# A fused attention and FFN layer: q' loads, weight loads and x transposes put in another place of their queues

## What was changed

The loads of q' of tiles 0 and 1 move from behind the whole first stage to right behind the second group's store of q'. The x transposes on TensorE and the norm steps that feed them move between the matmuls. The eight pieces of w1, which had waited for pT, x2T and uT, wait for other events, in other numbers. A piece of w2 waits for those rows of the last context that read its space, no longer for all of it. Two more column blocks of the first FFN group come ahead of the last context. The second x2T also waits for the sixth piece of w2, and the router of the first group comes behind block 28 in place of 21.

```diff
@@ -345,16 +345,22 @@
         b = i if i < 6 else i - 6
         for c in range(HC):
             tok = am_part(i, 1, c, b, [free[b]] if c == 0 else ())
-        t = i - 4
-        if t == 0:
+        if i == 4:
+            norm_next()
             transpose_x(0)
+            am_out(i, 1, b, tok)
+        elif i == 5:
             norm_next()
+            norm_apply()
             am_out(i, 1, b, tok)
+            transpose_x(1)
+        elif i == 6:
+            am_out(i, 1, b, tok)
+            transpose_x(2)
+            transpose_x(3)
+            norm_next()
         else:
-            if t != 2:
-                norm_next()
             am_out(i, 1, b, tok)
-            transpose_x(t)
     t_amm = tok
 
 
@@ -371,6 +377,12 @@
     for t in range(NQT, NKT):
         fetch_x(t)
     t_rw = DG(rwb[:, :], rwr[:, :])
+
+    t_qt, t_s = {}, {}
+
+    def load_q(i):
+        t_qt[i] = DS(qt[i % 2][:, :], qs[i],
+                     [t_qs[i], t_s.get((i - 2, 3))])
 
 
     t_qs = [None] * NQT
@@ -415,7 +427,7 @@
         free[b] = A(lambda e: e.copy(o, bank[b]), [tok, t_qs[4], t_qs[8]])
         t_bm.append(free[b])
 
-    norm_at = {0: (0, 1, 2, 6), 1: (0, 3, 6), 3: (2, 4, 6)}
+    norm_at = {0: (0, 1, 2, 6), 1: (0, 3, 6), 3: (1, 3, 5, 7)}
     for g in range(NQG):
         toks = []
         for j in range(HC):
@@ -425,32 +437,34 @@
             if g == 2 and j == 0:
                 norm_apply()
             project_q(g, j, toks)
-            if j % 2 == 1 and g < 3:
-                transpose_x(4 * (g + 1) + j // 2)
+            for k, at_j in enumerate((1, 3, 5, 6) if g == 0
+                                     else (0, 2, 4, 6)):
+                if g < 3 and j == at_j:
+                    transpose_x(4 * (g + 1) + k)
         d = DS(qs[4 * g:4 * g + 4].rearrange("k p f -> p k f"),
                qst[g % 3][:, :].rearrange("p (k f) -> p k f", k=4), toks)
         for k in range(4):
             t_qs[4 * g + k] = d
+        if g == 1:
+            load_q(0)
+            load_q(1)
     for n in range(16):
-        if n in (1, 3, 5, 7, 9):
+        if n in (1, 3, 5, 7):
             norm_next()
-        elif n == 10:
+        elif n == 8:
             norm_apply()
         form_b(n)
     t_bmm = Q.now("tensor")
 
 
-    t_qt, t_xf = {}, {}
-    t_s, t_exp, t_cf, t_resc, t_pT = {}, {}, {}, {}, {}
+    t_xf = {}
+    t_exp, t_cf, t_resc, t_pT = {}, {}, {}, {}
+    t_rows = []
     t_ctx, t_ub, t_uT, t_out = {}, {}, {}, {}
     t_x2, t_x2s, t_xnb, t_xns = {}, {}, {}, {}
     t_rstd = {}
     pair_free = {}
     out_free = [free[6], free[7]]
-
-    def load_q(i):
-        t_qt[i] = DS(qt[i % 2][:, :], qs[i],
-                     [t_qs[i], t_s.get((i - 2, 3))])
 
     def load_x(i):
         t_xf[i] = DG(xf[i % 3][:, :], xo[i * 128:(i + 1) * 128, :],
@@ -526,7 +540,10 @@
                 tok = MM(bank[4 + hf], pT[p][:, kb * 128:(kb + 1) * 128],
                          xn[:, kb * H + hf * 512:kb * H + (hf + 1) * 512],
                          kb == 0, kb == NKT - 1, aft,
-                         kb == NKT - 1 and hf == 1)
+                         hf == 1 and (kb == NKT - 1 or
+                                      i == NQT - 1 and kb % 4 == 3))
+                if i == NQT - 1 and hf == 1 and kb % 4 == 3:
+                    t_rows.append(tok)
         t_ctx[i] = tok
 
     def copy_u(i):
@@ -616,7 +633,7 @@
     t_x2T, t_w1, t_w2, t_f1 = {}, [], [], {}
 
     def load_x2T(g):
-        war = [t_pT[NQT - 2 + g]] if g < 2 else [t_f1[(g - 2, NFC - 1)]]
+        war = [t_pT[NQT - 2 + g]] + t_w2[5:6] if g < 2 else [t_f1[(g - 2, NFC - 1)]]
         t_x2T[g] = DT(x2T[g % 2][:, :].rearrange("p (c t) -> p c t", t=512),
                       xns[g * 512:(g + 1) * 512, :],
                       [t_xns[4 * g + k] for k in range(4)] + war)
@@ -636,10 +653,8 @@
                     "p (c o) -> p c o", c=4),
                 w2[n * 512:(n + 1) * 512, :].rearrange("(c p) o -> p c o",
                                                        p=128),
-                [t_ctx[NQT - 1]]))
-
-    load_q(0)
-    load_q(1)
+                [t_rows[n]]))
+
     load_x(0)
     load_x(1)
     for c in range(4):
@@ -829,17 +844,16 @@
             t_ys[t].append(DS(y[t * 128:(t + 1) * 128, c], o[:, c],
                               [t_y[t]]))
 
-    load_w1(0, t_pT[NQT - 2])
-    load_w1(1, t_x2T[0])
-    load_w1(2, t_x2T[0])
+    for n, after in enumerate((None, t_pT[NQT - 2], t_pT[NQT - 2],
+                               t_x2T[0], t_x2T[0], t_x2T[0],
+                               t_pT[NQT - 1], t_pT[NQT - 1])):
+        load_w1(n, after)
     copy_u(NQT - 2)
     transpose_u(NQT - 2)
-    for n in range(3, 8):
-        load_w1(n, t_uT[NQT - 2])
     out_proj(NQT - 3)
     finish_a(NQT - 3)
     finish_b(NQT - 3)
-    for fc in range(4):
+    for fc in range(6):
         ffn1(0, fc)()
     context(NQT - 1)
     load_w2()
@@ -848,7 +862,7 @@
     out_proj(NQT - 2)
     finish_a(NQT - 2)
     finish_b(NQT - 2)
-    for fc in range(4, 16):
+    for fc in range(6, 16):
         ffn1(0, fc)()
     held = [ffn1(0, fc) for fc in (16, 17, 18)]
     out_proj(NQT - 1)
@@ -861,10 +875,11 @@
     for g in range(4):
         if g + 1 < 4:
             load_x2T(g + 1)
-        for fc in range(19 if g == 0 else 0, 22):
+        when = 29 if g == 0 else 22
+        for fc in range(19 if g == 0 else 0, when):
             ffn1(g, fc)()
         router(g)
-        for fc in range(22, NFC):
+        for fc in range(when, NFC):
             ffn1(g, fc)()
         load_x2r(4 * g)
         load_x2r(4 * g + 1)
```

## What the kernel has to compute

```python
def attn(x, W_qkv, W_out):          # x: (4, 4096, 1024)
    y = jnp.einsum('bsh,oh->bso', x, W_qkv).reshape(*x.shape, 3)
    q, k, v = (y[..., 0], y[..., 1], y[..., 2])
    scores = jnp.einsum('bqh,bkh->bqk', q, k) / np.sqrt(1024)
    attn = jax.nn.softmax(scores, axis=-1)
    ctx = jnp.einsum('bqk,bkh->bqh', attn, v)
    return jnp.einsum('bsh,oh->bso', ctx, W_out)

def ffn(x, router_w, w1, b1, w2, b2):
    router_probs = jax.nn.softmax(jnp.matmul(xt, router_w), axis=-1)
    top_k_probs, top_k_indices = jax.lax.top_k(router_probs, 2)
    top_k_probs = top_k_probs / jnp.sum(top_k_probs, axis=-1, keepdims=True)
    combine = jnp.einsum('tk,tke->te', top_k_probs, one_hot)
    expert_out = jnp.matmul(jax.nn.gelu(jnp.matmul(xt, w1) + b1), w2) + b2
    return expert_out * jnp.sum(combine, axis=-1, keepdims=True)

x = x + layernorm(attn(layernorm(x), W_qkv, W_out))
x = x + layernorm(ffn(layernorm(x), router_w, w1, b1, w2, b2))
```

## Baseline

| what | value |
| --- | --- |
| time, median of 3 runs (lowest to highest) | 1135.4 us (1132.52 to 1249.89) |
| time of the profiled execution | 1133.49 us |
| its span on the slowest core (all cores) | 1131.9 us (1118.7 to 1131.9) |
| TensorE busy in matmuls | 1073.1 us (95%) |
| VectorE, ScalarE, GpSimd busy | 342.6, 317.4, 95.6 us |
| chain that ended last: TensorE, DMA, SyncE's queue | 82%, 8%, 3% |
| stretch 108 to 158 us: TensorE busy, granted clock, DMA share | 37.00 us, 0.90, 1.09 |
| stretch 640 to 692 us: the same | 52.00 us, 1.00, 1.12 |
| stretch 692 to 761 us: the same | 54.12 us, 0.95, 1.01 |
| TensorE's wait for the router's VectorE part (rl), once | 1.9 us |

### Its profile

The page is one execution under the profiler, slowest core; times in us unless marked ns, Lnnn a source line. Parts: engine busy times, 40 slices in busy tenths (PEclk is TensorE's granted clock), DMA queues, the critical chain, the costliest instruction groups (busy, mean ns, idle before and its releaser), DMA issues.

```text
span 1131.9 us, 13916 instructions; the slowest of 8 cores (1118.7 to 1131.9 us)
## 1 busy us (share of the span) xinstructions
PE 1073.1 (95%) x5120; PEld 486.9 (43%) x5120; DVE 342.6 (30%) x705; ACT 317.4 (28%) x517; POOL 95.6 (8%) x169
## 2 busy tenths in 40 slices
PE   5899959999999999999999999879999999999996
PEld 2344424444444444444444444324444444444443
DVE  0653704333333334433333222004002300230033
ACT  0554412223223323333232322201440044014300
POOL 7230000000000000000000040000000000000000
PEclk9999979999999999999999999999999999999999
DMA  9999952234444433334347999983401130121012
GB/s 128 165 180 193 185 121 55 67 84 103 102 102 103 103 84 87 82 81 96 84 103 150 131 133 177 168 177 115 94 1 38 56 93 1 38 74 39 1 38 74
DMA packets 154834, 110.54 MB, mean 98 GB/s; under 512 B 119696, under 2 KB 129936, under 8 KB 154768
## 3 DMA queue, kind: packets, MB, share of 16 engines
q0 software_dynamic: 31120, 62.94, 28.5%
q1 hardware_dynamic: 123648, 46.72, 21.1%
HBM read 88.69 MB, written 25.17 MB: 101 GB/s over the span
## 4 chain that ended last, share of the span: by engine, by line
PE 82%; DMA 8%; SPq 3%; DVE 2%; issue 2%; ACT 1%; POOL 1%; another core or an unknown queue 1%; DVEq 0%; POOLq 0%; ACTq 0%
PE pAll L115 81%; DMA xns<-xnb 4%; SPq L111 2%; DMA wkb<-wk 2%; DMA uT<-ub 1%; POOL wkb L109 1%; ACT xnT L310 0%; DVE st L260 0%; PE pAll L119 0%; POOL wqb L109 0%; DVE st L262 0%; DMA qt<-qs 0%; DVE xn L277 0%; ACT pb L485 0%
## 5 line engine op out<-in xcount | busy, mean ns | idle before, releaser
L115 PE MATMUL pAll<-xnT,qt 128*128 128x512 bf16 x1024 | 227.6, 381 | 14.9 <-DMA qt<-qs 13.0
L115 PE MATMUL pAll<-x2T,w1b 128*128 128x512 bf16 x1024 | 222.9, 379 | 3.6 <-DVE rl L725 1.9
L115 PE MATMUL pAll<-xn,pT 128*128 128x512 bf16 x1024 | 223.6, 379 | 0.0
L115 PEld LDWEIGHTS pAll<-xnT,qt 128*128 128x128 bf16 x1024 | 100.5, 98 | 137.5 <-issue 18.2
L115 PEld LDWEIGHTS pAll<-x2T,w1b 128*128 128x128 bf16 x1024 | 99.6, 98 | 124.1 <-issue 5.6
L115 PEld LDWEIGHTS pAll<-xn,pT 128*128 128x128 bf16 x1024 | 100.2, 98 | 120.9
L479 DVE TENSOR_REDUCE nmx<-pAll 128x1 f32<-128x1024 f32 x64 | 78.2, 1223 | 212.0 <-PE pAll L115 212.0
L485 ACT ACTIVATE pb<-pAll,nmx 128x1024 bf16<-128x1024 f32 x64 | 71.3, 1114 | 188.1 <-DVE nmx L479 188.1
L115 PE MATMUL pAll<-w2b,h1b 128*128 128x512 bf16 x512 | 113.6, 379 | 7.7 <-DMA w2b<-w 7.7
L115 PE MATMUL pAll<-w2b,h1a 128*128 128x512 bf16 x512 | 115.9, 385 | 3.6 <-DMA w2b<-w 3.6
L822 ACT ACTIVATE x2r<-x2r,nm 128x1024 f32<-128x1024 f32 x15 | 17.2, 1148 | 225.5 <-DVE nm L820 225.5
(11 more groups left out here) (85 smaller groups left out, 590.2 us busy)
## 6 DMA issues: line engine op xcount, KB each, us to landing
xf<-xo POOLq DMA_DIRECT2D x16, 512.0 KB, 4.4
x2s<-xf POOLq DMA_DIRECT2D x16, 512.0 KB, 2.9
w1b<-w POOLq DMA_DIRECT2D x8, 1024.0 KB, 22.6
w2b<-w POOLq DMA_DIRECT2D x8, 1024.0 KB, 73.9
x2r<-x2s POOLq DMA_DIRECT2D x16, 512.0 KB, 4.4
y<-yt SPq DMA_DIRECT2D x15, 512.0 KB, 2.6
xn<-xo POOLq DMA_DIRECT2D x16, 256.0 KB, 30.6
xn<-xr POOLq DMA_DIRECT2D x16, 256.0 KB, 52.2
```

The lines of the kernel that those rows point to most:

```text
L115: e.matmul(o, l, m, start=f, stop=s), after, sig)
```

## Expected

TensorE, busy 1073.1 of 1131.9 us, sets the end, so closing its idle stretches is the gain. Terms for q', x transposes, w2, clock and router sum to 34 us; less a few for new waits, 1135 - 31 = 1104, range 1095 to 1119.

## Measured

Change in run time: -1.4%.

The changed kernel took 1117.07 us (median of 4 runs, lowest 1115.85) against 1133.96 us for the kernel before, measured beside it; the ratio is 0.9862, with a 95% interval of 0.9816 to 0.9908. So the change gained 15.6 us by the ratio, some 1.4% (16.9 us by the two medians). The forecast of 1104 us was on the right side, and the time lies inside its range of 1095 to 1119, by 2 us; but the gain is half of the 31 us that it named, and the likeliest class, faster by over 2%, did not come about.

The account below looks back on a forecast made before the run.

Parts of the forecast that it names:

- the likeliest class, faster by over 2%: Whole kernel: a time below 1112.7 us, given a chance of 0.75.
- the keys "by then done or nearly so": First scores: two chunks start at once; DMA transposes for the third and fourth are by then done or nearly so.
- The 1.5 us for the clock: After the q' wait: about 1.5 us from matmuls running slow when work resumes, added to the 13 us.
- the 453 ns against 379: Six matmuls after the q' wait took 453 ns each against the usual 379, cited beside the clock's 1.5 us.
- The x transposes, 4.5 us: First stage: x transposes moved one slot ahead of their consumer save about 4.5 of 5.2 us waited for copies.
- the q' term: First tile's scores: q' loaded some 65 us earlier removes TensorE's 13 us wait, plus about 1.5 for the clock.
- w2, 11 us and 2 for the clock: End of attention: w2 issued about 10 us earlier closes its wait, 11 us, plus 2 for the slow clock afterwards.
- The router's 2 us: End of attention: 2 us counted for the router.
- New waits, for which 3 us were left: Whole kernel: of the 34 us summed, a few were left for new waits, so 31 were forecast.
- The opposing case of the forecast: End of attention: early w1 delays uT and x2T some 40 us, all gain is lost, time near 1142 us.

Follow-up runs that it names:

- the end of attention alone: Kernel before with only the changed gates of w1, w2 and x2T, the six FFN blocks and the moved router: 1126.62 us against 1136.28, ratio 0.9921.

## Afterwards

### Why the prediction had the side right and the gain too large

**The main cause of the outcome.** The change gained 15.6 us by the ratio (0.9862; 1133.96 to 1117.07 us), half of the forecast's 31, because two things shortened and one of them ran into a second wait. The wait for w2 closed: the second product of the first FFN group fell from 69.9 to 55.3 us on the slowest core. In the first stage, where the forecast had 19 us, that core gained 4.1 and the median core 8.8, because the wait of 13.0 us for q' became one of 12.3 us (3.7 to 12.3 by core) for the last keys, and those were held up by three residual loads of 512 KB that GpSimd issues in the middle of the transposing DMAs. With these loads held until the keys had landed, and nothing else changed, the last ten transposes took 17.85 us of SyncE's queue instead of 28.19 on that core, TensorE waited at most 2.0 us for keys on any core, and the kernel took 1107.94 us, ratio 0.9762 to the kernel before: a gain of 27 us, where the forecast had 31.

Over the whole chip the two ends of the change gave about as much: the q' loads alone took the kernel before to 0.9915 of its time, a gain of 9.7 us, and the end of attention alone to 0.9921, a gain of 9.0 us. Their product, 0.984, lies within the interval of the whole change.

**The step that failed: the keys "by then done or nearly so".** The forecast let the first two chunks of scores start at once with q' there, and took it that the last two would find their transposed keys ready. So it counted the whole wait as that for q', 13 us plus 1.5 for the clock. The q' loads alone moved ahead gave 9.7 us (ratio 0.9915), and with them TensorE waited for keys on seven of eight cores, 1.1 to 8.1 us. Before, the transposes had left SyncE's queue at 153.56 and TensorE went on with q' at 157.83; the row of the longest wait names only the last of the things waited for, and the next stood right behind it. The forecast also took the keys' time as given. In the changed kernel TensorE could go on with them only at 154.2 to 163.1 us, by core, and the time of the kernel is that of the slowest core. The residual loads lay among the transposes before the change too, behind the wait for q'. So they show why so little of the 13 us came back; why the transposes left the queue 7.3 us later than before on the slowest core (on the others between 1.6 us earlier and 4.4 later) they do not show by themselves, and the runs leave that open.

The 1.5 us for the clock did not come back on this core either. Behind the wait for q' 48 matmuls had taken 12.34 us at a mean granted clock of 0.85, against 10.52 at full clock, so the size was about right; the 453 ns against 379 that the forecast leaned on are not alike, since 379 is the mean of records that overlap. Behind the wait for the keys a like stretch took 13.31 us, at 0.79.

**The x transposes, 4.5 us.** Their waits went, as forecast (5.2 us before, none of them in the changed kernel's list), and bm was begun 6.6 us earlier. But this end of the stage is set by the keys, whose chain does not run through TensorE: VectorE normalizes the last tile at 134.22 us where it had done so at 134.53. With the transposes and norm steps in their old places the rest of the change took 1115.25 us (ratio 0.9829), no slower than the whole. The gain was real on TensorE and was waited away. Adding it to the q' term was the mistake: both shorten the same path, and a third thing ends it. With the residual loads held it showed at one point, some 3.5 us at the end of the first scores in one profile of each kernel; the whole times, 1107.94 us with and 1108.32 without (ratios 0.9762 and 0.9790), do not tell the two apart.

**w2, 11 us and 2 for the clock.** Right in size. The waits for w2, 11.3 us on the slowest core and 3.0 to 14.0 by core, went on all cores, and the product was 14.7 us shorter on the slowest, the rest being the low clock behind the waits (sixteen matmuls had taken 6.23 us at 733.07, and 3.61 once the clock was back). It took less than the forecast counted on: w2 was issued 6.1 us earlier and not 10, the last five w1 pieces 7 to 15 and not 15 to 20. With w1 gated as before and the other gates as changed (and the residual loads held), waits for w2 of 2.3 to 6.8 us were left on seven cores, so the earlier w1 has a part in it; how the rest divides between the gates of w2 and the held second x2T was not run. The router's 2 us were right as well: its wait of 1.9 us is gone, and between the last output projections and the second product 3.9 us were gained, the two added blocks set aside.

**New waits, for which 3 us were left.** They took 6.6 us on the slowest core, from tile 1's scores to the last but one output projection: 1.4 for x2T, 3.2 for gelu, 1.7 in which sixteen matmuls took 5.30 us instead of 3.61, and 0.3 that no row accounts for. The opposing case of the forecast, x2T held up by w1, was there, but small: x2T kept SyncE's queue for 21.83 us instead of 4.21, and TensorE waited 1.4 us for it. With the residual loads held and w1 gated as before it kept it for 6.84 us, and then TensorE waited 4.7 us for gelu instead. That points to the two added blocks: there are four banks for six blocks, and ScalarE ends the norm of an earlier tile and loads its gelu table first, so that gelu begins only at 645.02 us. A kernel with four blocks and the other gates was not run, so this part is read from the traces and not tested by itself.

**The sum.** 4.1 in the first stage, less 6.6 in the new waits, plus 3.9 and 14.7, is 16.1 us on core 2, whose spans differ by 16.3 (1131.9 to 1115.6).

What also stays open is why three small loads cost the transposes that much (10.3 us for 1.5 MB), and why the cores of one chip fare so differently in it.

### What to carry to other kernels

A long wait for one transfer tells only which of several came last. Before the whole wait is counted as gain, look up when each of the others landed, and what is under way beside them; two gains ahead of the same late arrival don't add. Where transposing DMAs are on the critical path, gate loads that nobody needs yet behind them, and measure it: here the residual loads, which nothing read before 215.8 us in the changed kernel, cost it about 1% of its time.

### What was not expected of the hardware

Transposing DMAs and ordinary loads that run beside each other lengthen each other. On core 2 ten transposes of key tiles (256 KB each) took 28.19 us of SyncE's queue with three loads of 512 KB issued among them, and 17.85 us without; the tiles landed 5.3 us after their issue in the median and 16.1 at most, against 4.3 and 6.2. The three loads took 6.9 to 14.7 us to land, against 5.1 to 7.0 when they were issued behind the transposes. One x2T transpose took 4.21 us of its queue with one piece of w1 issued, 21.83 with three. The Trainium skill says, in "DMA: Bandwidth & Descriptors", section "Issuing engines are not separate DMA queues", that the DMAs of all issuing engines run on the same 16 DMA engines and interleave; these runs agree, since loads on GpSimd's queue lengthened transposes on SyncE's. The Trainium skill also says, in "Advanced Engine Details and Errata", section "X-Bar Transpose (TRN2)", that transposing DMAs are as fast as regular ones; the traces agree in the stretch of attention, where a uT transpose of 256 KB landed in 3.1 us and a q' load of the same size in 2.9, both in the median. They show too that this pace is not kept with other loads beside it, as the key tiles above.
